# Turned keys with x stationary, a running maximum through partial minima, and all points on GpSimd

## What was changed

The keys of a block are now made with x as the stationary operand and the weights moving, in 8 products of 128 pixels each, so that they come out with pixels on partitions; the exponentials need no turning. The maximum per channel is then along partitions: VectorE takes a partial minimum over the 8 products, TensorE turns that 128 x 128 tile, VectorE reduces it into the running minimum, TensorE turns that column, broadcast, into a row on every partition, ScalarE copies it out of PSUM, VectorE subtracts it from the keys, and ScalarE takes the exponential in place. Three PSUM buffers hold keys. GpSimd makes the points of all eight tiles, with ScalarE's scaled copies spread over the key blocks and the convolution. The partial sum of second moments is saved out of PSUM and put back with one product; the head's last moments, and eight of the tail's, change place.

```diff
--- before.py
+++ after.py
...
-TAIL_BEFORE, TAIL_AFTER = (0, 4), (4, 9)
+TAIL_BEFORE, TAIL_AFTER = (0, 8), (8, 9)
...
-MOMENTS_AFTER = {1: (0,), 2: (1,), 5: (2, 3), 7: (4, 5), 9: (6,), 10: (7,), 11: (8,), 12: (9,)}
-MOMENTS_LATE = (10, 11)
+MOMENTS_AFTER = {1: (0,), 2: (1,), 5: (2, 3), 7: (4, 5), 9: (6,), 10: (7,), 11: (8,), 12: (9, 10)}
+MOMENTS_LATE = (11, 12)
...
-POOL_TILES = (0, 5, 6, 7)
-POOL_EARLY = 1
-DVE_TILES = (1, 2, 3, 4)
...
-FIRST_WINDOWS = 10
-DVE_JOBS = (2, 2, 2, 2, 2, 2, 2, 2, 2, 2, 1, 1, 1, 1, 0, 0)
+FIRST_WINDOWS = (3, 6, 9)
+SCALED_KEYS = {0: (1, 0), 2: (1, 1), 3: (1, 2), 4: (2, 0), 6: (2, 1), 8: (2, 2), 9: (3, 0), 11: (3, 1), 12: (3, 2), 13: (4, 0), 15: (4, 1)}
...
-SCALED_BESIDE = ((-1, 0, 1), (3, 4, 6), (8, 9, 11))
+SCALED_BESIDE = {-1: ((4, 2), (5, 0)), 0: ((5, 1),), 2: ((5, 2),), 3: ((6, 0),), 5: ((6, 1),), 7: ((6, 2), (7, 0)), 9: ((7, 1),), 11: ((7, 2),)}
...
-            for b in MOMENTS_LATE:
-                head_moments(b)
-            keep_clock(WARM_KEYS, ident[:, :], warm_ps)
-            def key(b):
...
+            def key(b, begin, end):
+                if begin == 0 and b >= KEYS:
+                    pe.wait_ge(shifted, b - KEYS + 1)
+                for i in range(begin, end):
+                    last = pe.matmul(key_ps[b % KEYS][:, i, :], block_of(b)[:, i * 128:(i + 1) * 128], wk_now[:, :], start=True, stop=True)
+                if end == 2 * SUB:
+                    last.then_inc(key_done, 1)
+            def turn_part(b):
+                pe.wait_ge(part_ready, b + 1)
+                if b == 1:
+                    pe.wait_ge(cov_kept, 1)
+                elif b:
+                    pe.wait_ge(row_ready, b)
+                pe.transpose(min_ps[b > 0], part_min[b % 2], ident[:, :]).then_inc(part_turned, 1)
+            def turn_max(b):
+                pe.wait_ge(max_ready, b + 1)
+                pe.transpose(row_max_ps[b > 0], neg_max[:, b + 1:b + 2].to_broadcast([CH, CH]), ident[:, :]).then_inc(max_turned, 1)
+            def gram_product(b, begin, end):
+                if begin == 0:
+                    pe.wait_ge(turned_loaded[b % TURNED], 16 * (b // TURNED + 1))
+                    if b:
+                        pe.wait_ge(gram_added, b)
+                    else:
+                        pe.wait_ge(query_ready, 1)
+                    pe.wait_ge(exp_ready, b + 1)
+                for i in range(begin, end):
+                    last = pe.matmul(gram_ps, e_turned[:, b % 2, i, :], xt[:, b % TURNED, i, :], start=(i == 0), stop=(i == 2 * SUB - 1))
+                if end == 2 * SUB:
+                    last.then_inc(gram_done, 1)
...
+                    if at == 0:
+                        pe.wait_ge(cov_kept, 1)
+                        pe.matmul(cov_ps, ident[:, :], cov_saved, start=True, stop=False)
...
-            key(0)
-            key(1)
-            head_moments(HEAD_BLOCKS - 1)
-            for b in range(BLOCKS):
-                if b and b + 1 < BLOCKS:
-                    key(b + 1)
-                turn(b, 0)
-                turn(b, 1)
-                if b:
-                    gram_product(b - 1)
-                else:
-                    pe.wait_ge(query_scaled, 1)
-                    pe.transpose(query_ps, wq_raw[:, :], ident[:, :])
-                    pe.transpose(mean_rows_ps, mean_columns, ident[:, :]).then_inc(query_turned, 1)
-            split_tail(*TAIL_BEFORE)
-            gram_product(BLOCKS - 1)
+            key(0, 0, 2 * SUB)
+            pe.wait_ge(*head_freed(HEAD_BLOCKS - KEYS + 1))
+            key(1, 0, SUB + 2)
+            turn_part(0)
+            key(1, SUB + 2, 2 * SUB)
+            pe.wait_ge(*head_freed(HEAD_BLOCKS - KEYS + 2))
+            key(2, 0, 2)
+            turn_max(0)
+            key(2, 2, 2 * SUB)
+            pe.wait_ge(query_scaled, 1)
+            pe.wait_ge(row_ready, 1)
+            pe.transpose(query_ps, wq_raw[:, :], ident[:, :])
+            pe.transpose(mean_rows_ps, mean_columns, ident[:, :]).then_inc(query_turned, 1)
+            for b in MOMENTS_LATE:
+                head_moments(b)
+            key(3, 0, SUB)
+            turn_part(1)
+            key(3, SUB, 2 * SUB)
+            turn_max(1)
+            gram_product(0, 0, SUB + 2)
+            turn_part(2)
+            gram_product(0, SUB + 2, 2 * SUB)
+            key(4, 0, SUB)
+            turn_max(2)
+            key(4, SUB, 2 * SUB)
+            turn_part(3)
+            gram_product(1, 0, SUB)
+            turn_max(3)
+            gram_product(1, SUB, 2 * SUB)
+            for b in range(2, BLOCKS):
+                if b + KEYS < BLOCKS:
+                    key(b + KEYS, 0, SUB)
+                if b + 2 < BLOCKS:
+                    turn_part(b + 2)
+                if b + KEYS < BLOCKS:
+                    key(b + KEYS, SUB, 2 * SUB)
+                if b + 1 == BLOCKS:
+                    pe.wait_ge(row_ready, BLOCKS)
+                    split_tail(*TAIL_BEFORE)
+                gram_product(b, 0, SUB)
+                if b + 2 < BLOCKS:
+                    turn_max(b + 2)
+                gram_product(b, SUB, 2 * SUB)
             split_tail(*TAIL_AFTER)
...
+            def take_row(b):
+                act.wait_ge(max_turned, b + 1)
+                if b:
+                    act.wait_ge(shifted, b)
+                act.activation(max_row, row_max_ps[b > 0], ACT.Identity).then_inc(row_ready, 1)
...
+            def exp_block(b):
+                act.wait_ge(shifted, b + 1)
+                act.activation(e_turned[:, b % 2], e_turned[:, b % 2], ACT.Exp, scale=-1.0).then_inc(exp_ready, 1)
...
+                if b:
+                    exp_block(b - 1)
+                if b == 1:
                     act.wait_ge(query_turned, 1)
                     act.activation(wq_now[:, :], query_ps, ACT.Identity)
                     act.activation(mean_rows, mean_rows_ps, ACT.Identity).then_inc(query_ready, 1)
                     act.activation(wv_sb[:, :], wv_sb[:, :], ACT.Identity, scale=rstd[:, 0:1]).then_inc(value_scaled, 1)
-                if b in SPLIT_TAIL:
-                    tail_high_part(SPLIT_TAIL.index(b))
+                    act.wait_ge(head_summed, HEAD_BLOCKS)
+                    act.activation(cov_saved, cov_ps, ACT.Identity).then_inc(cov_kept, 1)
+                take_row(b)
+                if b in SCALED_KEYS:
+                    scale_points(*SCALED_KEYS[b])
+                if b in FIRST_WINDOWS:
+                    high(0, FIRST_WINDOWS.index(b))
+                if b - 1 in SPLIT_TAIL:
+                    tail_high_part(SPLIT_TAIL.index(b - 1))
+            exp_block(BLOCKS - 1)
+            tail_high_part(TAIL_BLOCKS - 1)
...
+            beside_pair(-1)
...
+            def partial_max(b):
+                dve.wait_ge(key_done, b + 1)
+                if b >= 2:
+                    dve.wait_ge(part_turned, b - 1)
+                dve.tensor_reduce(part_min[b % 2], key_ps[b % KEYS].rearrange("n s c -> n c s"), mybir.AxisListType.X, ALU.min).then_inc(part_ready, 1)
             def running_max(b):
-                dve.wait_ge(key_done, b + 1)
+                dve.wait_ge(part_turned, b + 1)
                 if b:
                     dve.wait_ge(max_ready, b)
+                dve.tensor_scalar(lesser, min_ps[b > 0], 1.0, neg_max[:, b:b + 1],
+                                  ALU.mult, ALU.min, accum_out=neg_max[:, b + 1:b + 2]).then_inc(max_ready, 1)
+            def shift(b):
+                dve.wait_ge(row_ready, b + 1)
                 if b >= 2:
-                    dve.wait_ge(et_done, 2 * (b - 2) + 2)
-                dve.tensor_scalar(e_block[:, b % 2, :], key_ps[b % 2], 1.0, neg_max[:, b:b + 1],
-                                  ALU.mult, ALU.min, accum_out=neg_max[:, b + 1:b + 2]).then_inc(max_ready, 1)
+                    dve.wait_ge(gram_done, b - 1)
+                dve.tensor_tensor(e_turned[:, b % 2], key_ps[b % KEYS], max_row.unsqueeze(1).broadcast_to([128, 2 * SUB, CH]), ALU.subtract).then_inc(shifted, 1)
...
-            def points_step(t, step):
...
-            for b in range(BLOCKS):
-                if b >= 2:
-                    add_gram(b - 2)
-                if b + 1 < BLOCKS:
-                    running_max(b + 1)
-                if 0 <= b - FIRST_WINDOWS - 1 < PAIRS:
-                    low(0, b - FIRST_WINDOWS - 1)
-                for _ in range(DVE_JOBS[b]):
-                    next_job()
-            for n in range(TAIL_BLOCKS - 1):
-                split_low(n)
+            partial_max(0)
+            running_max(0)
+            partial_max(1)
+            shift(0)
+            partial_max(2)
+            running_max(1)
+            shift(1)
+            running_max(2)
+            for b in range(3, BLOCKS):
+                partial_max(b)
+                add_gram(b - 3)
+                shift(b - 1)
+                running_max(b)
+                if b - 1 in FIRST_WINDOWS:
+                    low(0, FIRST_WINDOWS.index(b - 1))
```

(78 more changed lines are left out.)

136 lines of the change are left out of this document (34 added, 102 removed).

## The program it belongs to

```python
# layer 0: v = gn(x), flattened to n = 128 * 128 pixels
qkv = einsum('bchw,oc->bohw', v, w_qkv)          # 4 heads of 32
k = softmax(k, axis=-1)                           # over all pixels
context = einsum('bhdn,bhen->bhde', k, v)
out = einsum('bhde,bhdn->bhen', context, q)
x = x + einsum('bchw,oc->bohw', out, w_out) + b_out
# layer 1
x = x + conv3x3(gn(x), weight)
```

## Baseline

| what | value |
|---|---|
| median of 3 runs | 230.43 us (230.36 to 230.8) |
| profiled execution, its own time | 230.44 us |
| its span in the profile, slowest core | 228.6 us |
| PE busy | 221.9 us (97%) |
| DVE busy | 191.0 us (84%) |
| ACT busy | 117.0 us (51%) |
| POOL busy | 85.5 us (37%) |
| granted PE clock, all 40 slices | 0.9 or more of full speed |

### Profiler output for the unedited kernel

The page is one execution under the profiler, slowest core; times in us unless marked ns, Lnnn a source line. Parts: engine busy times, 40 slices in busy tenths (PEclk is TensorE's granted clock), DMA queues, the critical chain, the costliest instruction groups (busy, mean ns, idle before and its releaser), DMA issues.

```text
span 228.6 us, 3607 instructions; the slowest of 8 cores (227.5 to 228.6 us)
## 1 busy us (share of the span) xinstructions
PE 221.9 (97%) x1355; PEld 191.1 (84%) x1355; DVE 191.0 (84%) x274; ACT 117.0 (51%) x197; POOL 85.5 (37%) x55
## 2 busy tenths in 40 slices
PE   8889999999999999999999999999999999999993
PEld 8789997687689999999988877877887777877993
DVE  0798883999899987987558999899999999999744
ACT  2366782766356447769054754846571725321221
POOL 1089997000000000000429573599999920000000
PEclk9999999999999999999999999999999999999999
DMA  5999996022342243341000000404004022404333
GB/s 147 255 317 324 335 322 234 1 95 94 108 168 96 95 158 119 92 139 48 1 3 0 0 0 3 185 0 169 16 3 183 0 86 97 181 7 183 156 122 92
DMA packets 7313, 26.51 MB, mean 116 GB/s; under 512 B 768, under 2 KB 1792, under 8 KB 6400
## 3 DMA queue, kind: packets, MB, share of 16 engines
q1 hardware_dynamic: 6880, 26.09, 33.4%
q10 hardware_dynamic: 416, 0.20, 0.3%
HBM read 17.89 MB, written 8.39 MB: 115 GB/s over the span
## 4 chain that ended last, share of the span: by engine, by line
PE 83%; DMA 9%; SPq 4%; DVE 2%; issue 0%; DVEq 0%
PE psum L580 15%; PE psum L586 15%; PE psum L581 15%; PE psum L458 13%; PE psum L431 12%; DMA x_all<-in_x 9%; PE psum L443 6%; SPq L338 4%; PE psum L392 1%; PE psum L468 1%; PE psum L398 1%; DVE x_stats L830 1%; PE psum L552 1%; PE psum L539 1%; SPq L340 0%
## 5 line engine op out<-in xcount | busy, mean ns | idle before, releaser
L580 PE MATMUL psum<-win_hi,wc_hi 128*128 128x512 f32 (+1 forms) x162 | 59.8, 375 | 0.0
L581 PE MATMUL psum<-win_lo,wc_hi 128*128 128x512 f32 (+1 forms) x162 | 59.3, 372 | 0.0
L586 PE MATMUL psum<-win_hi,wc_lo 128*128 128x512 f32 (+1 forms) x162 | 42.8, 372 | 0.0
L913 DVE TENSOR_TENSOR win_lo<-points,win_hi 128x1024 fp32r<-128x1024 f32 x24 | 37.6, 1585 | 1.6 <-ACT win_hi L670 0.9
L1151 POOL TENSOR_TENSOR pool_sums<-x_all 128x1024 f32<-128x1024 f32 x4 | 11.2, 2798 | 68.1 <-issue 57.9
L581 PEld LDWEIGHTS psum<-win_lo,wc_hi 128*128 128x128 f32 x162 | 30.6, 189 | 5.8
L580 PEld LDWEIGHTS psum<-win_hi,wc_hi 128*128 128x128 f32 x162 | 30.5, 188 | 5.8
L586 PEld LDWEIGHTS psum<-win_hi,wc_lo 128*128 128x128 f32 x162 | 28.9, 189 | 6.0
L458 PE MATMUL psum<-space 128*128 128x129 f32 x256 | 31.3, 274 | 0.0
L431 PE MATMUL psum<-x_all,wk_now 128*128 128x256 f32 (+1 forms) x96 | 30.0, 450 | 0.0
L458 PEld LDWEIGHTS psum<-space 128*128 128x128 f32 x256 | 29.8, 191 | 0.2 <-issue 0.2
(11 more groups left out here) (170 smaller groups left out, 334.5 us busy)
## 6 DMA issues: line engine op xcount, KB each, us to landing
space<-in_x_turned SPq DMA_DIRECT2D x16, 516.0 KB, 3.5
x_all<-in_x SPq DMA_DIRECT2D x15, 512.0 KB, 13.4
out<-stage SPq DMA_DIRECT2D x7, 1024.0 KB, 3.9
base<-in_conv_weights SPq DMA_DIRECT2D x1, 576.0 KB, 17.9
x_all<-in_x SPq DMA_DIRECT2D x2, 256.0 KB, 19.8
out<-stage SPq DMA_DIRECT2D x1, 512.0 KB, 3.4
chain_firsts<-in_chain_weights SPq DMA_DIRECT2D x1, 256.0 KB, 18.1
out<-stage SPq DMA_DIRECT2D x1, 256.0 KB, 2.3
```

The source lines that it names most:

```text
L580: pe.matmul(place, wc_hi[:, i, w], hi, start=(c == 0), stop=False)
L581: pe.matmul(place, wc_hi[:, i, w], lo, start=False, stop=False)
L586: last = pe.matmul(place, wc_lo[:, i, w], win_hi[t % 2][:, i, quads, dx:dx + WIDTH], start=False, stop=(c == KSIZE - 1))
L913: dve.tensor_tensor(lo, pair_of(points_of(t), pair), hi.bitcast(f32), ALU.subtract).then_inc(win_lo_ready, 1)
```

## A guess before measuring

TensorE was taken to bound the key stage. The 9.4 us gained over 16 blocks, less 3 for the end, 1 for the lows and 0.5 for moments, gave about 5 us: 225.5 us, range 222.5 to 229.5.

## Timing with the edit

The kernel now needs 4.4% more time.

The changed kernel takes 241.2 us (median of 4 runs, 240.48 to 241.41) against 230.62 us before: ratio 1.0444, 95% interval 1.0412 to 1.0476. It is 10.6 us slower, where 5 us faster was forecast.

What follows compares the result with a forecast made beforehand.

Steps and rivals of the forecast that it cites:

- forecast as 3.80: Key stage: a block becomes 1.79 + 1.79 + 0.22 = 3.80 us on TensorE, 0.59 us less than 4.39 us.
- The strongest way to the other side: Key stage: strided PSUM read doubles the partial minimum's 1.28 us, VectorE bounds at 4.6 us a block, about 236 us; slower 0.13.
- VectorE kept up: Key stage: VectorE's work per block was put at some 3.3 us, under TensorE's 3.8 us.
- 9.4: Key stage: gain in us over 16 blocks, each 0.59 us shorter without the turning.
- 0.5 us for the moments: Cost of the restored moments and the later head moments, about 0.5 us.
- the window and tail lows in the stage and the start of the convolution I take 1 us: Key stage and convolution start: VectorE's SBUF subtractions slow beside GpSimd, 1.70 us against 1.22 alone; 1 us lost.
- 3 us for the drained end: End of key stage: no keys left to cover the loop through the transposes, an estimated 3 us of idle TensorE.

## Review

### Why the prediction was wrong

In short: 5 us faster was forecast and 10.6 us slower was measured. The main cause is that GpSimd makes the points of all tiles: with that half of the change alone the kernel took 9.1 us more than before, where the forecast had 1 us for it. The second is one VectorE instruction that stood in the wrong place at the end of the key stage, 6.1 us.

**What held.** TensorE did bound the key stage, and a block fell from 4.39 us to 3.79 us, forecast as 3.80. The strongest way to the other side, a partial minimum of double length because of its strided read of PSUM, did not happen: it took 1.22 us. (Its price was also a little high: 2 x 1.28 and the other terms are 4.5 us a block, not 4.6.) VectorE kept up, but for the two blocks named below. With the points on GpSimd in both, and the end of the stage in good order, the turned keys gained 4.8 us (235.08 us against 239.89 us with the old keys), 5.2 us by the stretch up to the second power. The terms of the forecast that belong to this half come to 5.9 us (9.4 less 3 for the end and 0.5 for the moments). The 0.5 us for the moments were not measured by themselves.

**The step that failed: "the window and tail lows in the stage and the start of the convolution I take 1 us".** "Lows" are the low parts: ScalarE makes a rounded copy of an operand, its high part, and VectorE subtracts that from the original, between two tiles in SBUF, to get the low part. The step is the price of the other half of the change, all points on GpSimd, and it is the main cause. With the old keys kept and only the points moved to GpSimd, the kernel took 239.89 us instead of 230.83: 9.1 us for that half alone. It fell in three places.

In the key stage and the folding behind it, 2.1 us with the old keys, of which 1.6 us are one wait of TensorE at the stage's end, behind two low parts that took 4.34 us together. With the new keys two window low parts of 2.27 and 2.37 us made two blocks of 4.50 and 4.60 us instead of 3.79, 1.5 us.

At the start of the convolution, 1.9 us: after GpSimd's power (the reciprocal root of the second normalisation), which this start waits for, GpSimd went straight on with tile 4, and ScalarE's copies for tiles 4 and 5 stood ahead of the weights in its order, one of them waiting 1.67 us for GpSimd. The forecast gave this start a share of its 1 us, but did not see that the copies now stood on the path.

In the convolution, 5.1 us, which the sum had no term for. It used the 1.70 us of a low part beside GpSimd against 1.22 us alone for the stage and the start only. But with tile 4 added, GpSimd has more work beside the convolution (70.6 us of its instructions from 112 us on against 57.6), and the low parts there rose from 1.64 to 2.01 us in the mean. TensorE had waited for nothing in the convolution and now waited 2.8 us or more for VectorE. Before the change there was room for the slowing: with GpSimd doing nearly nothing for tiles 5 to 7, so that part of the points was left out, the kernel before was no faster, at 108.25 us for the convolution against 108.28. With more of it the room ran out.

With GpSimd waiting after the power as it did before, and ScalarE's copies behind the weights, 1.9 us of the start and 1.9 us of the convolution came back, and the low parts there took 1.70 us. With nearly no GpSimd work for tiles 4 to 7 as well (again part of the points left out) the last 3.3 us came back too, and the convolution took 108.2 us as before the change. Those 3.3 us are GpSimd's work in two ways: TensorE waited 1.1 us for VectorE, and 1.5 us for weights that ScalarE made late because it waited 2.99 us for GpSimd's result for tile 5.

The Trainium skill, SBUF — State Buffer, section "Who interferes with whom", says that a VectorE instruction with two SBUF inputs contends with a GpSimd instruction that reads SBUF, and calls the ports that they share an exclusive lock. The trace agrees: a low part that started 0.07 us after a GpSimd subtraction of 2.35 us took 3.36 us, about the rest of that one and its own 1.22 us, while VectorE's instructions on PSUM kept their 1.22 us.

**The second step that failed: 3 us for the drained end.** The forecast drained it in the best order. In such an order, with one instruction moved, TensorE was idle there for 2.5 us, so 3 us were about right for it. But in the changed kernel the low part of the first of the last three blocks (their second moments are taken at the stage's end) stands ahead of the last block's partial minimum on VectorE, and waits there 2.58 us for ScalarE, which makes the high part behind block 14's row. The minimum came 3.6 us late, TensorE stood for 3.25 us, its clock fell from 2.4 to 1.2 GHz (granted 0.50), and the two products with the turned x behind it took almost twice their time. Moving that one low part behind the last subtraction brought 6.1 us (241.2 to 235.08 us); filling the hole with matmuls whose results nobody uses, nothing else changed, brought 3.0 us in this stretch in the median of the cores (2.3 us of time, 238.91 us in all). So 3.1 us were the wait and 3.0 us the clock. In good order the stage and the folding took 3.0 us less than in the kernel before.

The sum closes: 3.1 us to the second power (2.1 for GpSimd's share, 5.2 gained by the turned keys, 6.1 lost by the order), 1.9 at the start, 5.1 in the convolution, 10.1 us of the 10.6 measured. Against the forecast, 8.1 us are the points on GpSimd (9.1 instead of 1), 6.1 the order at the end and 0.7 the turned keys, 14.9 of 15.7 us. Open: GpSimd's 2.1 us were measured with the old keys, and that they are the same with the new ones is taken, not shown; why the other start gave 1.9 us in the convolution too was not isolated; and no kernel had turned keys with the points left on VectorE.

### What to carry to other kernels

Before work is moved to an idle engine, look at the engine that shares something with it, in the stage where the moved work ends up: VectorE at 99% beside a TensorE at 100% had no room for longer instructions, however idle GpSimd was. To know how much room there is, thin the other engine's work and look again, as busy time can hold time lost beside it: here 9.97 of 10 us fell to 6.97. When a loop that hid a long dependence runs out, write down each engine's order for the last two rounds, and put whatever waits for another engine behind what the bounding engine needs next. And a hole on TensorE is to be priced with the half rate that can follow it, where TensorE is the bound: it doubled the one at the end of the key stage. In the convolution, where TensorE waited for VectorE, cores whose clock fell to 0.83 took as long as those whose clock did not.

### What the runs showed of the hardware

- GpSimd delays VectorE by waiting in turn, so far as the rows show it: low parts of 128 x 1024 took 1.22 us alone and up to 3.36 us when they started just behind a GpSimd subtraction. The other way round, one that started 0.09 us ahead of a GpSimd instruction kept its 1.22 us, and GpSimd's 128 x 512 took 2.26 us instead of 1.27. VectorE instructions with one input in PSUM did not change. Two other VectorE sums between SBUF tiles in the convolution took 1.65 and 2.16 us in the mean in the changed kernel, and 1.23 and 1.22 us with GpSimd thinned.
- A reduction that reads PSUM with a step of 128 elements took 1.22 us for 128 x 1024 values, no longer than one that subtracts from the same values in order.
- Behind a wait of 3.25 us on a TensorE that had been busy, the granted clock was 0.50 from 102 to 110 us, 1.2 instead of 2.4 GHz; on two of the eight cores it was back at 1.00 from 106 us on. With the low part moved, the waits there, up to 1.69 us, left it at 1.00. In the convolution of the changed kernel it was 0.50 from 182 to 184 us, behind a wait of 1.86 us. The Trainium skill, TensorE: Matmul & The Clock Gate, section "What's actually happening", has the array's clock gated to half its rate by how busy it has been; these rows agree.
